# First gather of a graph layer: x loaded transposed, the square root moved, three PSUM banks for the row sums; edges laid out in step order

## The chip, the cores and the metric

The kernel runs on one core of a Trainium2 chip. The metric is device time in microseconds of one execution. Engines are named as in the profile: PE is TensorE, PEld its weight loads, DVE VectorE, ACT ScalarE, POOL GpSimd, SP SyncE.

## The reference, cut to what matters

One layer on N = 6250 nodes of 256 features with E = 200,000 edges, sorted by `dst`: two GAT layers on the normalised x, a linear attention with second-order features on the same normalised x, and a mixture of 8 experts on the result.

```python
def gat_layer(x, W, a_l, a_r, b, src, dst, num_nodes):
    z = (x @ W).reshape(num_nodes, heads, d)
    el, er = einsum('nhd,hd->nh', z, a_l), einsum('nhd,hd->nh', z, a_r)
    e = el[src] + er[dst]
    e = where(e > 0, e, 0.2 * e)
    ex = exp(e - segment_max(e, dst)[dst])
    alpha = ex / segment_sum(ex, dst)[dst]
    return segment_sum(z[src] * alpha[:, :, None], dst) + b
...
xn = layernorm(x)
x = x + gat2(relu(gat1(xn))) + mix(xn)      # gat1: 2 heads of 128; gat2: 1 head of 256
# mix: qkv = xn @ Wqkv.T; q and k normalised per head (8 heads of 32);
#      sums over all nodes of k(i) k(j) v, of k(i) v and of v; then y per query and a projection
x = x + experts(layernorm(x))
```

## The kernel before, in words

Nodes lie in 50 blocks of 128 (`NT`; 49 with nodes), edges in 1563 tiles of 128 (`ET`), padded to `COLS` = 1664 = 13 x 128 (`JT` = 13). A tile whose edges reach into the next block is handled twice, so the gathers go over `STEPS` = 1612 steps: one edge tile and one block of destination nodes each. The stages run one after the other, with a barrier between them:

1. `first_stage` (L161). The edge lists and x are loaded. VectorE, with small matmuls, finds which tile and which block each step has (`tile_of`, `first_node`, `block_of`) and at which edge each node's list begins (`first_edge`, with 50 gathers of rows at L264 and a count per row at L428). x is normalised on ScalarE (L522), transposed on TensorE (L473), copied (`xT`, L527) and projected to z (L481); z goes to memory (`ztab`, L320) one tile at a time, with two buffers (`s_zd`). x goes to `xtab` (L314). In the same stage a copy of `dst` shifted by one to either side is made by way of memory (`window`, `dx`), `src` is split into its low 7 bits and its block (`src_lo`, `far`), and 26 gathers (L271), each pair with transposes (L500) and two copies (L452, L453), bring `src` and `dst` into step order. Eight weight transposes (L507) end the stage.
2. `edge_softmax` (L562), once for each GAT layer (names end in `a` and `b`). First part (L573): `el[src]` is looked up for 98 units of 16 edge tiles: TensorE multiplies one-hot rows (`pick`, L702) with the table in four bf16 matmuls of 128 columns per tile (L649, L652), VectorE reduces a unit with a maximum (L707). The matrix `far` has two rows of ones, written by VectorE (L670), and two rows loaded from memory on ScalarE's queue (L610). Second part (L724): transposes into edge order (L741, L761), scans for `er[dst]` and the segment maximum, leaky ReLU, exponential (L805), stored to memory (L807). Third part (L811): 13 gathers per head bring the exponentials back in step order (L825), each tile is transposed and copied into `T["ex"]` (L842).
3. `gather_and_sum` (L899), the first gather. In each step GpSimd issues an indirect DMA of 128 rows of z (L879, ring of 16), ScalarE scales the row by the two heads' weights (L967, ring of 16), TensorE multiplies with a one-hot matrix (L1013) into one of `NB` = 2 PSUM banks `ps`, VectorE adds the bank to the block in `acc` (L1106). The loop over 49 rounds of 32 steps also carries one tile of the attention through: load of x (L944), normalisation on ScalarE at step 4 (L977), transposes on TensorE at step 9 (L1053), copy on ScalarE at step 12 (L982), projections on TensorE at 14 and 17 (L1058, L1063), norms on VectorE at 19 and 20, square root on ScalarE at 23 (L985), division at 26, features of the keys at steps 1, 5, ... 29, sums over the nodes in four PSUM banks `pK` (L1023) and side sums at step 6 (L1031). After the rounds come the last sums and 48 more steps.
4. `second_projection` (L1461), `edge_softmax` again, then `gather_and_mix` (L1198), the second gather, with the same steps for 256 columns and the queries' part of the attention; `divide_and_add`; `experts`.

The order on each engine is that of the code: an engine that waits in a step does nothing of the steps behind it. The places in the first gather at which ScalarE does:

```python
if n == 4:
    act.wait_ge(s_xl, i * 16 + 16)
    gated(act, "act", s_t, i + 1)
    act.activation(xs[:, :], xk[:, :], ACT.Identity, ...).then_inc(s_xs, 1)
if n == 12:
    act.wait_ge(s_t, i + 2)
    gated(act, "act", s_q, i * 2 + 2)
    act.copy(xT[:, :, :], pT[:, :, :]).then_inc(s_xt, 1)
if n == 23:
    act.wait_ge(s_n2, i + 1)
    act.activation(rt[:, :], nrm..., ACT.Sqrt).then_inc(s_rt, 1)
```

## Time and profile before

| | |
|---|---|
| median of 3 runs | 6482.27 us (6482.05 to 6482.45) |
| profiled execution, its own time | 6481.61 us |
| span of the profiled execution | 6479.6 us |
| granted TensorE clock, mean | 0.922 |
| first stage | 0 to 198 us |
| edge softmax, first layer | 198 to 638 us |
| first gather | 638 to 2852 us |
| second projection | 2852 to 2960 us |
| edge softmax, second layer | 2960 to 3246 us |
| second gather | 3246 to 5283 us |
| division, then experts | 5283 to 6479 us |

The stages are cut at the barriers between them. Within a stage all engines work side by side; the one that sets its length must be looked for in the stage's own waits.

### The profile page before, as it was taken

What the parts mean: (1) busy time and instruction counts of PE and PEld (TensorE: products, weight loads), DVE (VectorE), ACT (ScalarE), POOL (GpSimd) and SP (SyncE); (2) the same over time, 40 slices, a digit from 0 to 9 for tenths busy, and PEclk for the clock granted to TensorE, in tenths of its full rate; (3) what the DMA queues carried; (4) which work ended last, traced back from release to release, by engine and by line L of the source; (5) the groups of instructions that cost most, each with busy time, mean ns of one, the idle gap of its engine ahead of it and who ended that gap; (6) DMA issues with size and microseconds to landing.
All of it is one profiled execution on the core that took longest, in us unless ns stands there. A gap on an engine that the chain in (4) does not pass through costs nothing. (4 is left out here: it accounts for less than half of the span.)

```text
span 6479.6 us, 139542 instructions
## 1 busy us (share of the span) xinstructions
PE 5192.4 (80%) x32853; PEld 3578.8 (55%) x32853; DVE 3683.6 (57%) x7448; ACT 2666.7 (41%) x6829; POOL 3327.4 (51%) x3578
## 2 busy tenths in 40 slices
PE   4693778877887787766678888888888859999999
PEld 3692333333333333336556566656666628888888
DVE  5686666666666666657766656556566562222222
ACT  4000444444444444431045555555555523333333
POOL 4401677777777777733077777777777740000000
PEclk8795899999999999988889999999999969999999
DMA  6551333333333333326533333333333340000000
GB/s 214 127 183 58 99 105 101 102 104 104 101 103 104 103 101 104 104 71 183 174 110 114 114 114 114 114 114 114 114 114 115 114 143 5 5 6 6 5 6 6
DMA packets 292582, 631.35 MB, mean 97 GB/s; under 512 B 80902, under 2 KB 159505, under 8 KB 292410
## 3 DMA queue, kind: packets, MB, share of 16 engines
q0 software_dynamic: 162080, 431.46, 23.6%
q1 hardware_dynamic: 116410, 195.02, 9.1%
q10 hardware_dynamic: 14048, 4.37, 0.6%
q8 instruction: 18, 0.29, 0.0%
q14 instruction: 26, 0.21, 0.0%
HBM read 582.31 MB, written 48.27 MB: 97 GB/s over the span
## 5 line engine op out<-in xcount | busy, mean ns | idle before, releaser
L879 POOL DMA_INDIRECT g_row<-ztab,g_idx x1616 | 1540.8, 953 | 512.5 <-issue 484.9
L879 POOL DMA_INDIRECT w_row<-ztab,w_idx x1616 | 1531.6, 948 | 485.9 <-issue 428.2
L1013 PE MATMUL g_ps<-g_scaled,g_onehot 128*128 128x258 f32 x3232 | 1116.8, 449 | 455.3 <-DVE acc L1106 304.6
L1338 PE MATMUL w_ps<-w_scaled,w_onehot 128*128 128x257 f32 x3232 | 1123.0, 440 | 350.4 <-ACT w_scaled L1270 234.3
L1013 PEld LDWEIGHTS g_ps<-g_scaled,g_onehot 128*128 128x128 f32 x3232 | 564.4, 205 | 1188.6 <-ACT g_scaled L967 594.9
L1270 ACT ACTIVATE w_scaled<-w_row,ex 128x256 f32<-128x256 f32 x1616 | 813.2, 508 | 871.5 <-DMA w_row<-ztab,w_idx 863.9
L1414 DVE TENSOR_TENSOR acc<-acc,w_ps 128x257 f32 x1616 | 682.2, 422 | 764.8 <-PE w_ps L1338 689.7
L1106 DVE TENSOR_TENSOR acc<-acc,g_ps 128x258 f32 x1616 | 683.9, 423 | 717.7 <-PE g_ps L1013 516.3
L967 ACT ACTIVATE g_scaled<-g_row,ex 128x128 f32<-128x128 f32 x3232 | 986.4, 389 | 190.7 <-DMA g_row<-ztab,g_idx 108.7
L1338 PEld LDWEIGHTS w_ps<-w_scaled,w_onehot 128*128 128x128 f32 x3232 | 527.6, 202 | 679.6 <-ACT w_scaled L1270 543.6
L1710 DVE SCALAR_TENSOR_TENSOR acc<-f_pY,f_wt,acc 128x256 f32 (+1 forms) x400 | 175.4, 480 | 842.8 <-PE f_pY L1845 842.8
L1773 ACT ACTIVATE f_h<-f_pH,f_add,f_mul 128x256 f32<-128x256 f32 x800 | 407.8, 560 | 561.2 <-PE f_pH L1824 561.2
L1023 PE MATMUL g_pK<-g_KF,g_vpad 128*97 128x512 f32 (+1 forms) x800 | 483.0, 691 | 2.9 <-DVE g_KF L158 2.9
L1325 PEld LDWEIGHTS w_qY<-KVS,w_QT 128*128 128x128 f32 x3136 | 394.8, 191 | 29.4 <-ACT w_QT L1290 18.0
L1325 PE MATMUL w_qY<-KVS,w_QT 128*128 128x33 f32 x3136 | 386.5, 268 | 0.0
L1824 PE MATMUL f_pH<-f_h,f_w 128*128 128x256 f32 x1600 | 381.8, 381 | 0.6
L1824 PE MATMUL f_pH<-f_xT,f_w 128*128 128x256 f32 x1600 | 379.9, 380 | 0.9 <-ACT f_xT L1779 0.9
L1845 PE MATMUL f_pY<-f_wo,f_h 128*128 128x256 f32 x1600 | 380.5, 381 | 0.0
L1824 PEld LDWEIGHTS f_pH<-f_xT,f_w 128*128 128x128 f32 x1600 | 304.9, 191 | 42.9 <-issue 1.3
L1845 PEld LDWEIGHTS f_pY<-f_wo,f_h 128*128 128x128 f32 x1600 | 300.0, 190 | 47.1 <-issue 8.3
L1824 PEld LDWEIGHTS f_pH<-f_h,f_w 128*128 128x128 f32 x1600 | 300.1, 190 | 45.7 <-issue 6.9
L1311 PE MATMUL w_qT<-ident,w_QF 128*128 128x128 f32 x1764 | 283.8, 286 | 12.2 <-DVE w_QF L158 11.6
(418 smaller groups left out, 6380.2 us busy)
## 6 DMA issues: line engine op xcount, KB each, us to landing
l_loa<-src_lo_d SPq DMA_DIRECT2D x98, 512.0 KB
l_lob<-src_lo_d SPq DMA_DIRECT2D x98, 512.0 KB
g_row<-ztab,g_idx POOLq DMA_INDIRECT x1616
w_row<-ztab,w_idx POOLq DMA_INDIRECT x1616
xtab<-acc SPq DMA_DIRECT2D x1, 6400.0 KB, 28.1
ztab<-zs SPq DMA_DIRECT2D x50, 128.0 KB, 1.7
g_x<-xtab SPq DMA_DIRECT2D x50, 128.0 KB
ztab<-z_zs SPq DMA_DIRECT2D x50, 128.0 KB
```

The lines of the kernel that those rows point to most:

```text
L879: pool.indirect_dma_start(G[n][:, :], None, ztab, bass.IndirectOffsetOnAxis(ap=idx[:, slot, first + n:first + n + 1], axis=0)).then_inc(s_ ...
L967: ins = act.activation(GS[:, m, h * w:h * w + w], G[m][:, h * w:h * w + w], ACT.Copy, scale=T["ex"][:, bass.ds(at + n, 1), h])
L1013: pe.matmul(ps[n % NB][:, :], OH[:, m, :], GS[:, m, :], start=True, stop=True).then_inc(s_mm, 1)
L1023: pe.matmul(pK[h % 4][0:rows, :], values, KF[:, h % KEPT * MAIN:(h % KEPT + 1) * MAIN], start=False, stop=False, skip_group_check=True).th ...
L1106: dve.tensor_tensor(to, to, ps[n % NB][:, :], ALU.add).then_inc(s_add, 1)
L1270: act.activation(GS[:, m, 0:C], G[m][:, :], ACT.Copy, scale=T["ex"][:, bass.ds(at + n, 1), 0]).then_inc(s_gs, 1)
L1325: mm = pe.matmul(flat[:, h * V1:(h + nh) * V1], QT[:, g % 3, c % 4, :], rhs, start=False, stop=c == CH - 1, skip_group_check=True)
L1338: pe.matmul(ps[n % NB][:, :], OH[:, m, :], GS[:, m, :], start=True, stop=True).then_inc(s_mm, 1)
L1414: dve.tensor_tensor(to, to, ps[n % NB][:, :], ALU.add).then_inc(s_add, 1)
L1773: ins = act.activation(h[:, e % 2, c, :], p[e % 2][:, c, :], ACT.Relu, bias=add[:, layer, k:k + 1], scale=mul[:, layer, k:k + 1])
L1824: mm = pe.matmul(p[e % 2][:, m, :], w[:, e, c, m * P:m * P + P], h_of(c), start=c == 0, stop=c == 1)
L1845: mm = pe.matmul(pY[e % 2][:, u, :], h2[:, e % 2, c, u * P:u * P + P], wo[:, e, c, :], start=c == 0, stop=c == 1)
```

## The change

The change touches the first stage, the edge softmax and the first gather.

First gather: x is no longer loaded, normalised and transposed. The first stage stores its transposed normalised tiles in a new table `ntab`, and the first gather loads them straight into `xT`. The projections move to steps 8 and 11, their copies to 9 and 12, the norms to 13 and 14, the square root to 25, the division to 28; side sums to step 5. `ps` has three banks instead of two, `pK` three instead of four.

Edge softmax: `src` and `dst` are brought into step order in the first stage before anything else is derived from them, so the lookup has 101 units (`UNITS` from `STEPS`), the third part is gone, and TensorE and ScalarE transpose the exponentials at the end of the second part. The rows of ones in `far` come from memory. Transposes and copies go by four tiles at once.

First stage: 26 gathers before the 50, `window` gone, neighbours' values by two small DMAs on ScalarE's queue, `src_lo` and `far` stored from ScalarE's queue, `block_of` stored and loaded early, the zero fills of `er1` and `er2` stored early.

```diff
-UNITS = (ET + UA - 1) // UA
+UNITS = (STEPS + UA - 1) // UA
...
+        ntab = dram("ntab", ((TOK + 1) * P, C), F32)
...
@@ first_stage, GpSimd
-                pool.wait_ge(s_dw, 5 * 16)
+                pool.wait_ge(s_dw, 2 * 16)
+                for j in range(JT):
+                    off = bass.IndirectOffsetOnAxis(ap=T["tile_of"][:, j:j + 1], axis=0)
+                    for name, rows_of in (("dst", dst_rows), ("src", src_rows)):
+                        pool.indirect_dma_start(rows_of[:, j * P:j * P + P], None, D[name].rearrange("(t e) -> t e", e=P), off).then_inc(s_ge, 16)
                 for k in range(NT):
...
@@ first_stage, SyncE
+                sp.wait_ge(s_tiles, 1)
+                sp.dma_start(D["block_of"].rearrange("(p c) -> p c", c=JT), brow_i[:, :]).then_inc(s_wb, 16)
+                sp.wait_ge(s_wb, 16)
...
+                        sp.wait_ge(s_xt, i * 2 + (u + 1))
+                        sp.dma_start(ntab[bass.ds(i * (2 * P) + u * P, P), :], xT[:, u, :, :].rearrange("p c n -> p (c n)")).then_inc(s_nt[u], 16)
                         sp.wait_ge(s_zc, i * 2 + (u + 3))
                         sp.dma_start(ztab[bass.ds(i * (2 * P) + u * P, P), :], zs[:, u, :]).then_inc(s_zd[u], 16)
...
@@ first_stage, VectorE
+                dve.wait_ge(s_ge, 2 * JT * 16)
+                ch.inc(dve.tensor_tensor(local..., dst_rows..., bcast(T["first_node"][:, :], P), ALU.subtract))
+                ch.link(dve.tensor_copy(wi[:, :], src_rows[:, :]))
+                dve.sem_inc(s_l, 1)
...
+                for k in range(JS):
+                    a, b = 2 * k, min(2 * k + 2, JT)
+                    dve.wait_ge(s_m, k + 1)
+                    for part, to in enumerate((T["src_of"], T["dst_of"])):
+                        dve.tensor_copy(to[:, :].rearrange("p (r j) -> p j r", j=JT)[:, a:b, :], pp[k % 2][:, 0:b - a, part, :]).then_inc(s_r, 1)
...
@@ first_stage, ScalarE
-                def transposed(j, u):
+                def transposed(j, u, stored=None):
+                    if stored is not None:
+                        gated(act, "act", s_nt[u], stored * 16)
                     act.wait_ge(s_t, j + 3)
                     act.copy(xT[:, u, :, :], pT[u][:, :, :]).then_inc(s_xt, 1)
...
@@ edge_softmax, first part
+                    for row in (0, 32):
+                        sp.dma_start(far[row:row + 1, :, :].rearrange("a r e -> a (r e)"), D["ones"].rearrange("(a e) -> a e", a=1)).then_inc(s_ones, 16)
...
-                    for row in (0, 32):
-                        dve.memset(far[row:row + 1, :, :], 1.0).then_inc(s_rows, 1)
...
@@ edge_softmax, second part, ScalarE (the third part is removed)
-                        act.activation(vP[0][h][:, :], vP[0][h][:, :], ACT.Exp).then_inc(s_exd, 1)
-                        act.wait_ge(s_exd, h * 17 + 1)
-                        act.dma_start(D["ex"][h].rearrange("(p c) -> p c", c=COLS), vP[0][h][:, :]).then_inc(s_exd, 16)
-                        act.wait_ge(s_exd, h * 17 + 17)
+                        act.activation(vP[0][h][:, :], vP[0][h][:, :], ACT.Exp).then_inc(s_exp, 1)
+                        for n in range(h * per, h * per + per):
+                            _, a, b = groups[n]
+                            act.wait_ge(s_xm, n + 1)
+                            act.copy(T["ex"][:, :, h].rearrange("p (r j) -> p j r", j=JT)[:, a:b, :], px[n % 2][:, 0:b - a, :]).then_inc(s_xr, 1)
...
@@ gather_and_sum
-        H, L, NB, KEPT = 2, "a", 2, 4
+        H, L, NB, KEPT, BANKS, SIDES = 2, "a", 3, 4, 3, 2
...
-                    sp.wait_ge(s_xs, i + 1)
-                    sp.dma_start(xk[:, :], xtab[bass.ds(i * P + P, P), :]).then_inc(s_xl, 16)
+                    sp.wait_ge(s_q, i * 2 + 4)
+                    sp.dma_start(flat, ntab[bass.ds(i * P + P, P), :]).then_inc(s_xl, 16)
...
-                        if n == 4:
-                            act.wait_ge(s_xl, i * 16 + 16)
-                            gated(act, "act", s_t, i + 1)
-                            act.activation(xs[:, :], xk[:, :], ACT.Identity, scale=rs[:, bass.ds(i, 1)],
-                                           bias=shift[:, bass.ds(i, 1)]).then_inc(s_xs, 1)
-                        if n == 12:
-                            act.wait_ge(s_t, i + 2)
-                            gated(act, "act", s_q, i * 2 + 2)
-                            act.copy(xT[:, :, :], pT[:, :, :]).then_inc(s_xt, 1)
-                        if n == 23:
+                        if n == 25:
...
-                    gated(pe, "pe", s_add, at + (n + 1))
+                    gated(pe, "pe", s_add, at + (NB + n + 1 - back))
...
-                        if n == 9:
-                            pe.wait_ge(s_xs, i + 1)
+                        if n == 8:
+                            gated(pe, "pe", s_xl, i * 16 + 16)
                             gated(pe, "pe", s_sum, i + 2)
-                            for c in range(2):
-                                mm = pe.transpose(pT[:, c, :], xs[:, c * P:c * P + P], ident[:, :])
-                            mm.then_inc(s_t, 1)
-                        if n == 14:
-                            gated(pe, "pe", s_xt, i + 1)
                             for c in range(2):
                                 mm = pe.matmul(pQ[:, :], xT[:, c, :], wqkv[:, c, 0:2 * C], start=c == 0, stop=c == 1)
                             mm.then_inc(s_q, 1)
-                        if n == 17:
+                        if n == 11:
                             gated(pe, "pe", s_qv, i * 2 + 3)
```

## Rows read from the trace of the kernel before

**Rows 1.** Windows: length, busy us of PE, PEld, DVE, ACT, POOL, clock, DMA, GB/s

```profile
700.00:2700.00 2000.00, 1591.81 (x4891) 752.93 (x4892) 1309.47 (x3006) 942.75 (x3096) 1419.09 (x1525) 0.92 0.36 103
...
638.00:2852.00 2214.00, 1746.70 (x5350) 824.99 (x5350) 1445.68 (x3294) 1031.20 (x3381) 1551.42 (x1667) 0.92 0.36 102
...
3246.00:5283.00 2037.00, 1674.55 (x8916) 1224.86 (x8916) 1221.74 (x2465) 1087.41 (x2253) 1542.74 (x1667) 0.95 0.40 114
```

**Rows 2.** Single tiles: count, ns min/median/max, first and last start in us

```profile
L879 POOL DMA_INDIRECT g_row<-ztab,g_idx x1616: 940/946/1194, 640.3 to 2835.7; - x180
...
L879 POOL DMA_INDIRECT w_row<-ztab,w_idx x1616: 942/946/1175, 3247.3 to 5273.9; - x180
...
L1152 DVE TENSOR_TENSOR g_qn<-g_qkv,g_nrm x49: 417/419/420, 699.6 to 2777.6; 128x256 f32<-128x256 f32 x49
```

**Rows 3.** Waits between 700 and 2700 us: total us, times, longest

```profile
ACT g_xT L982 <- PE g_pQ L1053: 520.3, 46, 12.1
...
ACT g_rt L985 <- DVE g_nrm L1145: 395.3, 46, 8.6
...
PE g_ps L1013 <- DVE acc L1106: 280.4, 350, 1.8
POOL g_idx L870 <- ACT g_scaled L967: 121.4, 46, 3.4
...
ACT g_scaled L967 <- DMA g_row<-ztab,g_idx: 94.4, 182, 0.9
```

**Rows 4.** Costliest groups: count, busy us, mean ns, idle before and its releasers

```profile
L1013 PE MATMUL g_ps<-g_scaled,g_onehot 128*128 128x258 f32 x3232 | 1116.8, 449 | 455.3 <-DVE acc L1106 304.6 <-ACT g_scaled L967 118.0 <-issue 15.0
```

**Rows 5.** Softmax, first part: VectorE's timeline at its start; windows of both layers

```profile
212.99 6.88 DVE L670 MEMSET l_fara<- 1x8192 bf16 x1 [1.76 <-issue]
...
226.25 1.42 DVE L702 TENSOR_SCALAR l_picka<-l_loa,l_owna 128x2048 bf16<-128x2048 bf16 x2
...
230.00:500.00 270.00, 269.59 (x5890) 266.15 (x5889) 227.74 (x183) 0.00 (x0) 29.75 (x27) 1.00 0.56 181
...
2990.00:3140.00 150.00, 138.47 (x5026) 133.71 (x5023) 129.88 (x157) 0.00 (x0) 31.39 (x29) 0.99 0.82 279
```

**Rows 6.** DMA view, 198 to 240 us: busy tenths in 40 slices

```profile
DMA  0798999999940000000000299999999950004917
```

**Rows 7.** Timeline: last exponential and last copy of each layer's weights

```profile
597.13 1.59 ACT L805 ACTIVATE l_P01a<-l_P01a 128x1664 f32<-128x1664 f32 x1 [28.71 <-DVEq L799]
...
637.75 0.43 DVE L842 COPY ex<-x_pa 128x256 f32<-128x256 f32 x1 [2.07 <-PE x_pa L835]
...
3216.06 1.59 ACT L805 ACTIVATE l_P00b<-l_P00b 128x1664 f32<-128x1664 f32 x1 [38.19 <-DVEq L799]
...
3244.89 0.29 DVE L842 COPY ex<-x_pb 128x128 f32<-128x128 f32 x1 [1.47 <-PE x_pb L835]
```

**Rows 8.** Groups of instructions, shapes apart: the nearest transposes and copies

```profile
L741 PE MATMUL m_pt0a<-ident,l_vala 128*128 128x128 f32 x13 | 6.2, 480 | 11.4 <-DVE l_P00a L761 8.1 <-PEq L591 2.4 <-DVE l_P01a L761 0.9
...
L1290 ACT COPY w_QT<-w_qT 128x512 f32<-128x512 f32 x441 | 249.8, 566 | 37.3 <-PE w_qT L1311 36.5 <-issue 0.8
```

**Rows 9.** First stage: timeline of three engines, a DMA's landing, two windows

```profile
43.05 2.22 POOL L264 DMA_INDIRECT ex<-dst_f,row_tile  x1 [34.31 <-DMA window<-e_ends]
...
99.90 2.13 POOL L264 DMA_INDIRECT ex<-dst_f,row_tile  x1 [28.78 <-DVEq L430]
...
83.08 0.37 ACT L534 COPY zs<-p_Z 128x256 f32<-128x256 f32 x1 [34.66 <-DMA ztab<-zs]
...
196.06 0.69 PE L507 MATMUL p_w<-ident,wnat 128*128 128x128 f32 x2 [0.46 <-ACT wproj L559]
...
ztab<-zs SPq DMA_DIRECT2D x50, 128.0 KB, 1.7
...
100.00:120.00 20.00, 19.43 (x84) 12.21 (x84) 10.17 (x8) 18.20 (x56) 15.73 (x15) 1.00 0.44 136
...
60.00:80.00 20.00, 0.00 (x0) 0.00 (x0) 9.36 (x26) 0.00 (x0) 8.49 (x9) 0.50 1.05 370
```

More of the change, by code:

```diff
@@ L218, in first_stage @@
         s_zd = [sem(f"p_z_stored{u}") for u in range(2)]
+        s_nt = [sem(f"p_xT_stored{u}") for u in range(2)]
         rows = E // COLS
@@ L290, in _ @@
                     sp.dma_start(a.rearrange("(p c) -> p c", c=COLS), b[:, :]).then_inc(s_dw, 16)
-                sp.dma_start(D["window"][1:1 + P * COLS].rearrange("(p c) -> p c", c=COLS), df[:, :]).then_inc(s_dw, 16)
-                sp.dma_start(D["window"][0:1].rearrange("(a c) -> a c", a=1), ends[:, 0:1]).then_inc(s_dw, 16)
-                sp.dma_start(D["window"][1 + P * COLS:2 + P * COLS].rearrange("(a c) -> a c", a=1), ends[:, 1:2]).then_inc(s_dw, 16)
+                sp.wait_ge(s_zero, 1)
+                sp.dma_start(D["er1"].rearrange("(p c) h -> p (c h)", c=COLS), zero[:, :]).then_inc(s_ez, 16)
+                for h in range(2):
+                    half = D["er2"][h * P * COLS // 2:(h + 1) * P * COLS // 2, :]
+                    sp.dma_start(half.rearrange("(p c) h -> p (c h)", c=COLS // 2), zero[:, :]).then_inc(s_ez, 16)
+                sp.dma_start(D["ones"].rearrange("(p c) -> p c", p=P), ones_b[:, 0:SLOTS * UA]).then_inc(s_dz, 16)
                 sp.dma_start(wnat[:, 0:6, :], Wqkv.rearrange("(a p) c -> p a c", p=P)).then_inc(s_nw, 16)
@@ L329, in _ @@
                     sp.wait_ge(s_zd[u], PAIRS * 16)
+                    sp.wait_ge(s_nt[u], PAIRS * 16)
             @block.vector
@@ L482, in project, with pairs @@
                     mm.then_inc(s_z, 1)
-                turn(0, 0)
-                with pe.Fori(0, PAIRS - 1) as i:
-                    for u in range(2):
-                        turn(i * 2 + (u + 1), 1 - u)
-                        project(i * 2 + u, u)
+                def pairs(first, last_):
+                    with pe.Fori(first, last_) as i:
+                        for u in range(2):
+                            turn(i * 2 + (u + 1), 1 - u)
+                            project(i * 2 + u, u)
+                turn(0, 0)
+                pairs(0, K)
+                for k in range(JS):
+                    pe.wait_ge(s_l, 1)
+                    if k >= 2:
+                        pe.wait_ge(s_r, 2 * k - 2)
+                    for j in range(2 * k, min(2 * k + 2, JT)):
+                        for a, rows_of in enumerate((src_rows, local)):
+                            mm = pe.transpose(pp[k % 2][:, j % 2, a, :], rows_of[:, j * P:j * P + P], ident[:, :])
+                    mm.then_inc(s_m, 1)
+                pairs(K, PAIRS - 1)
                 turn(NT - 1, 1)
@@ L661, in _ @@
                     for r in range(left):
-                        unit(0, rounds * SLOTS + r, r, rounds * 32)
+                        unit(0, rounds * SLOTS + r, r % SLOTS, (rounds + r // SLOTS) * 32)
                 @block.vector
@@ L737, in _, with weights @@
                 def _(pe):
-                    for n in range(H * JT):
+                    for n, (h, a, b) in enumerate(groups):
                         if n >= 2:
                             pe.wait_ge(s_rd, n - 1)
-                        pe.transpose(pt[n % 2][:, :], val[:, n % JT:COLS:JT, n // JT], ident[:, :]).then_inc(s_mm, 1)
+                        for j in range(a, b):
+                            mm = pe.transpose(pt[n % 2][:, j - a, :], val[:, j:COLS:JT, h], ident[:, :])
+                        mm.then_inc(s_mm, 1)
+                    def weights(h):
+                        pe.wait_ge(s_exp, h + 1)
+                        for n in range(h * per, h * per + per):
+                            _, a, b = groups[n]
+                            if n >= 2:
+                                pe.wait_ge(s_xr, n - 1)
+                            for j in range(a, b):
+                                mm = pe.transpose(px[n % 2][:, j - a, :], vP[0][h][:, j * P:j * P + P], ident[:, :])
+                            mm.then_inc(s_xm, 1)
                     for h in range(H):
@@ L749, in _ @@
                             pe.transpose(pc[:, 0:1], rows_[:, 3, d:d + P], ident[0:1, 0:1]).then_inc(s_mr, 1)
+                            if d == 0 and h:
+                                weights(h - 1)
+                    weights(H - 1)
                 @block.vector
@@ L846 @@
+                        act.activation(vP[0][h][:, :], vP[0][h][:, :], ACT.Exp).then_inc(s_exp, 1)
+                        for n in range(h * per, h * per + per):
+                            _, a, b = groups[n]
+                            act.wait_ge(s_xm, n + 1)
+                            act.copy(T["ex"][:, :, h].rearrange("p (r j) -> p j r", j=JT)[:, a:b, :], px[n % 2][:, 0:b - a, :]).then_inc(s_xr, 1)
+                    act.wait_ge(s_xr, len(groups))
 RING = 16
@@ L1066, in _ @@
                     tile_sums(TOK, n)
-                for n in range(4):
+                for n in range(BANKS):
                     pe.wait_ge(s_kc, n + 1)
@@ L1586, in attention_layers @@
              "src": dram("src_f", (P * COLS,), F32), "dst": dram("dst_f", (P * COLS,), F32),
-             "window": dram("window", (P * COLS + 2,), F32),
-             "block_of": dram("block_of_d", (COLS,), I32),
-             "ex": [dram(f"ex{h}", (P * COLS,), F32) for h in range(2)]}
+             "ones": dram("ones_d", (SLOTS * UA * P,), BF16),
+             "block_of": dram("block_of_d", (COLS,), I32)}
         T = {"node": t("node", [P, NT]), "row_tile": t("row_tile", [P, NT], I32), "first_edge": t("first_edge", [P, NT], I32),
```

322 lines of the change are left out of this document (144 added, 178 removed).

## The prediction

> **What bounds the kernel now.** I read the busy time by stage first. Two stages, the two gathers, hold 4250 of the 6480 us of the span. Both handle 1616 steps, and in each step GpSimd issues one indirect DMA. They differ in length: 2214 us and 2037 us [rows 1]. The first and last starts of the single instructions say why [rows 2]. In the second gather the 1616 issues run from 3247.3 to 5273.9, which is 1.255 us each. One issue takes 0.946 us and 0.30 us lies between two of them, so that 1.25 us is what GpSimd can do: the second gather is bound by it. In the first gather the same issues run from 640.3 to 2835.7, or 1.359 us each. A round of 32 steps there takes (2777.6 - 699.6) / 48 = 43.3 us where GpSimd needs 40.2.
>
> The waits of the first gather name the cause [rows 3]. In the 46.2 rounds between 700 and 2700 us ScalarE waits 520.3 us, 11.3 per round, for TensorE's transposes of the normalised x (at step 12), and 395.3 us, 8.6 per round, for the squared norms from VectorE (the square root at step 23). Its own work is 942.75 / 46.2 = 20.4 us. With 94.4 us for landing rows (2.0 per round) this fills 42.3 of 43.3 us: ScalarE has hardly any slack though it is busy for less than half. GpSimd stands for 121.4 us behind it. TensorE works 34.5 us per round and waits 6.1 for VectorE's sums, with two PSUM banks between them; VectorE works 28.3 us [rows 1, 3].
>
> **The change in the first gather.** It removes ScalarE's normalisation at step 4, its copy at step 12 and TensorE's two transposes. x comes transposed from memory, loaded after the value projection of the tile before, most of a round early. So both waits on the way of ScalarE go: 11.3 us at once, and 8.6 us because the square root now stands at step 25 and its norms are made at step 14, not 20. ScalarE can be no more than 16 steps ahead of TensorE, so it meets that wait only when it is over 11 steps ahead, which a GpSimd-bound round does not allow for long.
>
> What is late next? ScalarE has some 20 us of work in 40. VectorE's 28 fits. TensorE is nearest: 34.5 us of work less 0.5 for the transposes is 34, and if all 6.1 us of waits for VectorE stayed, it would need 40.1, just the 40.2 of GpSimd. The third bank of row sums takes some of these waits away. The side sums, the projections and the norms move to steps 5 to 14 and make the first half of a round heavier for TensorE (15 steps at 2 x 0.35, at most 2 x 0.449 us [rows 4]), but 16 rows of buffer (20 us) stand ahead of it, so the mean counts. I take GpSimd as the bound, at the pace of the second gather: 1615 x 1.2549 = 2026.7 us in place of 2195.4, a gain of 168.7. After the last issue the first gather now needs 2852 - 2836 = 16 us, the second 9; the 48 rows after the key sums come faster with three banks, so I take 12. **First gather: 173 us less.** Bounds: at issue pace 1.2495 and an end of 9 us it is 184; if TensorE paces it at 41.5 us a round it is 173 - 49 x 1.35 = 107.
>
> **The change in the edge softmax, first part (both layers).** Edges are now laid out in step order before the softmax, so the lookup runs over 1612 steps and not 1563 tiles: 101 units instead of 98. A unit is 64 matmuls: 5890 of them in 270 us are 2.93 us a unit in the first layer, 5026 in 150 us 1.91 us in the second [rows 5]. Three more cost 8.8 and 5.7 us. In return two fills on one partition vanish, which stand at the head of the part with 8.6 us from one to the next (6.88 us busy, 1.76 before it), 17.3 us in both layers [rows 5]; the ones come by DMA from memory. That doesn't all come out: the store of `terms` in 16-byte pieces fills the DMA engines in the first ten slices of 1.05 us, until about 209 [rows 6], and the loads of `far` are behind it on ScalarE's queue. VectorE would be ready at 226.25 - 17.3 = 209. I take 15 of the 17.3 (bounds: 17.3, and 10 if the ones and the first rows land 5 us after that store). **6.2 us less in the first layer, 9.3 in the second.**
>
> **The change in the edge softmax, second and third part.** The third part goes: store of the exponentials, 26 (13) gathers back, a transpose and a copy each. From the start of the last exponential to the end of the last copy it is 638.2 - 597.1 = 41.1 us in the first layer, 3245.2 - 3216.1 = 29.1 in the second [rows 7]. In its place stand the exponential (1.6 us), 13 transposes at some 0.44 us (by estimate; the mean is 480 ns with what overlaps [rows 8]), 5.7 us, and 0.6 us for the last copy: 7.9 us. ScalarE's copies of 512 columns (0.566 us [rows 8]) are hidden under four transposes (1.8 us), and the strided writes would have to cost three times that to show. The first head's weights lie under VectorE's scans of the second head. Copies of four tiles at once save some 2 us more, as TensorE's two banks already hold eight tiles when VectorE comes. **35 us less and 23 us less.** If the strided copies took three times as long it would be 3 us less each.
>
> **The change in the first stage.** Now [rows 9]: GpSimd waits for the stored edges and their window until 43.05, does 20 gathers, stands for 28.8 us until 99.90 because VectorE waits for a square root that ScalarE reaches late. ScalarE itself waits 34.7 us, to 83.08, for the first store of z, which is behind the 6.4 MB of `xtab`. Then come 26 more gathers with a transpose and two copies each, and eight weight transposes at 1.15 us end the stage near 197.
>
> After: the window goes, so gathers begin near 37. Without its store and load, and with the index rows stored late, 1.7 MB and 1.3 MB (128 x 1664 elements of 4 bytes twice, of 2 bytes three times) are gone from ahead of `xtab`; at the 370 GB/s at which the engines are full that is 8 us. `xtab` also waits for the small `block_of` store, which empties the queue before it. Stores of z come through near 70, not 83. VectorE has most index arithmetic done by 87. But the tile loop gets a second store per tile, and `xT` of a parity may be written again only when its store has landed. SyncE issues it behind the store of z of the tile before, so two tiles take one tile's work of ScalarE (20 us / 14 = 1.43, from 56 instructions at four a tile [rows 9]), two issues at 0.45 and a landing of 1.7 us: 4.0 us or so with both transfers in flight, against 2.86. Forty-eight tiles from 70 on at 1.95 end at 164; the seven groups of step transposes after tile 20 put some 10 us between, the weights 9 more: 183. The other chain: groups at 106 to 115, then VectorE's marks (four operations 1664 wide, some 7 us), then five groups of row counts, each four operations 1280 wide and 6 us by estimate (eight such, cut at the ends, took 10.2 us between 100 and 120 us), the last three behind 10 gathers of 1.25 us each: 182. **13 us less**; bounds 0, if the loop takes 2.3 us a tile, and 30 if it keeps 1.43.
>
> The Trainium skill (DMA: Bandwidth & Descriptors, Anatomy of one DMA) puts a fixed cost of some 2.0 us on a DMA's completion, bytes at 436 GB/s on top: about 2.3 us by that page as an estimate. The trace has 1.7 us for the same 128 KB and I use that; by the page a tile would take 2.1 us and the stage would save 6 us and not 13.
>
> **Sum.** 173 + 6.2 + 9.3 + 35 + 23 + 13 = 259.5 us. 6479.6 - 259.5 = 6220.1 of span. The profiled execution took 6481.61, 2.0 more than its span, and the median is 0.7 above it: 6222.8, said as **6222 us**. The other stages keep their code.
>
> **The rivals.** (1) TensorE and VectorE pace the first gather: for it speak 34 us of work and the crowded steps 5 to 14; against it, that the second gather runs at GpSimd's pace with TensorE busy 82% and two banks. At 41.5 us a round: 6222 + 66 = 6288. (2) The first stage gives nothing or loses, because of the store chain: at 2.3 us a tile 6236, at 2.7 a tile (a landing of 3 us) 6255. (3) The first gather doesn't move, as the waits of ScalarE only change their name (it waits for VectorE at 25, and GpSimd behind it): the rest remains, 6395. (4) Slower than before: VectorE and TensorE answer one another step by step where the moved work stands. That decides from (259.5 / 49 = 5.3 us) 40.2 + 5.3 = 45.5 us a round, so 1.42 us a step, as long as an unshared bank would make it (0.7 of matmuls, 0.42 of sum, 0.3 of signals): 6500 at 45.9. Against it: the second gather does its steps at 1.255 us with the same sum and two banks.
>
> **How the numbers follow.** The forecast case has 0.68, (1) 0.16, (2) 0.10, (3) 0.04, (4) 0.02. The range goes from 6195 (issue pace, 11 less; 15 less in the first stage) to 6295, which takes in (1) and (2). What a measurement tells from no change is 0.2%, 13 us. Faster 0.97, same 0.01, slower 0.02.
>
> **What would show it.** In the profile after: rounds of 40.2 us; ScalarE's waits only for landed rows; GpSimd's issues 1.255 us apart; no third softmax part, the next stage 8 us after the last exponential began; 101 units; the first stage ending near 184, ScalarE waiting for its stores in the tile loop. The prediction is wrong if GpSimd still waits for ScalarE once a round, or TensorE for VectorE by over 6 us a round.

## The result, and the profile after

The changed kernel takes 6459.78 us (median of 8 runs, 6428.07 to 6467.56), the kernel before 6482.16 us (8 runs, 6479.35 to 6484.89). The ratio is 0.9959, with a 95% interval from 0.9942 to 0.9975: 22 us faster, where 260 were forecast. The profiled execution has a span of 6456.4 us, 23.2 less than before, at a mean granted clock of 0.907 (before 0.922).

Cut at the same marks as before, the stages show where the forecast went. The marks are the store of `terms` (start of a softmax), the first one-hot lookup, the first issue of each gather, the first instruction of the second projection and the first load of the division. Softmax parts 2 and 3 are counted from the last lookup.

| part | before, us | after, us | difference | forecast |
|---|---|---|---|---|
| first stage | 198.2 | 192.8 | -5.4 | -13 |
| softmax a: head, then 98 or 101 units | 28.1, 285.7 | 21.7, 295.8 | -6.4, +10.1 | -15, +8.8 |
| softmax a: parts 2 and 3 | 128.3 | 89.8 | -38.5 | -35 |
| first gather | 2222.1 | 2260.5 | **+38.4** | **-173** |
| second projection | 97.3 | 100.2 | +2.9 | 0 |
| softmax b: head, then units | 27.0, 185.8 | 20.3, 193.6 | -6.7, +7.8 | -15, +5.7 |
| softmax b: parts 2 and 3 | 74.8 | 51.1 | -23.7 | -23 |
| second gather | 2036.3 | 2036.7 | +0.4 | 0 |
| division and experts | 1196.0 | 1193.9 | -2.1 | 0 |

The softmax's units and its parts 2 and 3 are near their terms. The first stage and the two heads of the softmax brought less than half of theirs: everything outside the first gather gave 61.6 us (23.2 of span and the 38.4 that the gather lost) where 86.5 were forecast. The first gather, which should have brought 173 of 260 us, is longer than before. Its windows (same columns as [rows 1]) and single tiles (as [rows 2]):

```profile
700.00:2700.00 2000.00, 1563.52 (x4699) 807.33 (x4697) 1281.38 (x2942) 879.14 (x2941) 1379.86 (x1493) 0.85 0.34 101
```

```profile
L898 POOL DMA_INDIRECT g_row<-ztab,g_idx x1616: 940/946/1353, 600.1 to 2837.2; - x180
...
L1156 DVE TENSOR_TENSOR g_qn<-g_qkv,g_nrm x49: 424/425/426, 657.6 to 2781.5; 128x256 f32<-128x256 f32 x49
```

A round takes (2781.5 - 657.6) / 48 = 44.25 us where before had 43.3, and the granted clock of the stretch is 0.85 where it was 0.92 [rows 1, 2]. The waits between 700 and 2700 us (45.2 rounds) answer to [rows 3]:

```profile
ACT g_scaled L986 <- PE g_ps L1022: 1040.1, 181, 12.5
...
PE g_pK L1032 <- DVE g_KF L159: 213.7, 232, 1.8
POOL g_row L898 <- ACT g_scaled L986: 207.2, 135, 3.1
...
PE g_ps L1022 <- DVE acc L1110: 171.3, 222, 1.4
ACT g_rt L995 <- DVE g_nrm L1149: 79.1, 45, 1.9
...
PE g_ps L1022 <- ACT g_scaled L986: 39.6, 48, 1.3
```

ScalarE lost the wait for transposes (11.3 us a round) and most of that for norms (8.6, now 1.8). In their place it stands 1040.1 / 45.2 = 23.0 us a round for TensorE to free rows of its ring: it waits more than before. TensorE's waits for a free bank fell from 6.1 to 3.8 us a round, as three banks should do it, and 4.7 us appear at a place where [rows 3] has none: in front of the key sums, for the features from VectorE. TensorE's busy time and its waits make (1563.5 + 171.3 + 213.7 + 39.6) / 45.2 = 44.0 of 44.25 us.

TensorE's timeline shows one such place. Here TensorE is at step 31 of a round (key sum of the last head) and 3 of the next:

```profile
1319.09 1.07 PE L1032 MATMUL g_pK<-g_KF,g_vpad 128*99 128x512 f32 x2 [1.58 <-DVE g_KF L159]
1320.16 0.70 PE L1022 MATMUL g_ps<-g_scaled,g_onehot 128*128 128x258 f32 x2
1321.14 1.13 PE L1022 MATMUL g_ps<-g_scaled,g_onehot 128*128 128x258 f32 x4 [0.28 <-DVE acc L1110]
1323.62 0.81 PE L1022 MATMUL g_ps<-g_scaled,g_onehot 128*128 128x258 f32 x2 [1.35 <-DVE acc L1110]
1325.94 1.89 PE L1032 MATMUL g_pK<-g_KF,g_vpad 128*33 128x512 f32 x2 [1.51 <-DVE g_KF L159]
```

VectorE in the same stretch has the features of a head, the normalised keys, two copies and then 1.23 us of one-hot rows:

```profile
1318.27 0.68 DVE L159 TENSOR_TENSOR g_KF<-g_KF,g_numbers 128x512 f32<-128x512 f32 x1
...
1321.68 1.23 DVE L882 TENSOR_TENSOR g_onehot<-g_numbers,dst_of 128x1024 f32<-128x1024 f32 x1 [0.62 <-DVE g_numbers L1166]
...
1325.12 0.68 DVE L159 TENSOR_TENSOR g_KF<-g_KF,g_numbers 128x512 f32<-128x512 f32 x1
```

The key sum follows the features of its head by two steps in the order of the code. Two banks allow TensorE a lead of two steps over VectorE's sums, so it met the features just made. A third bank allows three, and TensorE spends the third step standing at the key sum. The key sum that begins at 1325.94 takes 1.89 us where the one at 1319.09 took 1.07. The windows of 4 us (columns as in [rows 1]) show why: after the stretches with the long waits the granted clock is at its lower level, 0.50, that is 1.2 GHz, and this twice in a round.

```profile
1300.00:1304.00 4.00, 1.80 (x6) 0.60 (x4) 3.21 (x8) 2.38 (x9) 3.09 (x4) 0.95 0.37 107
1304.00:1308.00 4.00, 3.59 (x6) 1.80 (x7) 1.95 (x5) 1.43 (x5) 1.90 (x3) 0.50 0.23 64
1308.00:1312.00 4.00, 4.00 (x12) 2.59 (x11) 2.74 (x6) 0.95 (x4) 3.09 (x4) 0.70 0.40 114
1312.00:1316.00 4.00, 3.22 (x13) 1.80 (x12) 2.86 (x7) 3.83 (x14) 3.01 (x4) 1.00 0.38 109
...
1324.00:1328.00 4.00, 2.49 (x5) 0.43 (x4) 2.54 (x6) 0.00 (x0) 3.09 (x5) 0.51 0.34 98
1328.00:1332.00 4.00, 4.00 (x20) 2.75 (x20) 1.44 (x3) 0.00 (x0) 3.09 (x4) 0.64 0.33 98
```

Before 1304 TensorE was busy for 1.80 of 4 us: VectorE was at the norms of step 14 and the one-hot rows of step 16. Before 1324 it waited for VectorE again, as shown. The kernel before falls to the low level at similar places, but less: in windows of 1 us between 1300 and 1520 us it does so eight times, 34 us in all, six of them for only 3.2 to 3.4 us; the kernel after does it ten times, each for 6.8 us, 68 us in all. Over the whole stretch, with the share at the low level taken as 2 x (1 - clock), it is 2 x 0.15 x 44.25 = 13.3 us a round after and 2 x 0.08 x 43.3 = 6.9 before.

### The profile page after: what moved, and what is told of

It reads as the page before. It is cut to its first block and busy times, and to the rows that moved or that the text cites. A ratio compares the mean times of both kernels' runs of the same rounds, so it can differ in the third digit from the quotient of the medians.

```text
span 6456.4 us, 139866 instructions
## 1 busy us (share of the span) xinstructions
PE 5194.4 (80%) x33132; PEld 3673.9 (57%) x33132; DVE 3654.7 (57%) x7385; ACT 2627.0 (41%) x6743; POOL 3282.8 (51%) x3539
## 5 line engine op out<-in xcount | busy, mean ns | idle before, releaser
L1022 PE MATMUL g_ps<-g_scaled,g_onehot 128*128 128x258 f32 x3232 | 1070.6, 455 | 263.6 <-DVE acc L1110 190.4
L1022 PEld LDWEIGHTS g_ps<-g_scaled,g_onehot 128*128 128x128 f32 x3232 | 651.2, 218 | 822.4 <-issue 417.3
L1032 PE MATMUL g_pK<-g_KF,g_vpad 128*33 128x512 f32 (+2 forms) x800 | 501.2, 714 | 233.8 <-DVE g_KF L159 233.8
L1032 PEld LDWEIGHTS g_pK<-g_KF,g_vpad 128*33 128x33 f32 (+2 forms) x800 | 82.9, 146 | 398.0 <-issue 398.0
```

The costliest lines, as they stand in the source:

```text
L1022: pe.matmul(ps[n % NB][:, :], OH[:, m, :], GS[:, m, :], start=True, stop=True).then_inc(s_mm, 1)
L1032: pe.matmul(pK[h % BANKS][0:rows, :], values, KF[:, h % KEPT * MAIN:(h % KEPT + 1) * MAIN], start=False, stop=False, skip_group_check=True ...
```

## The experiments

Three theories stood at the start. **A**: TensorE and VectorE pace the round, and a wait at the key sums, two steps behind the features, makes the third bank useless. **B**: the moved projections and norms crowd steps 5 to 16, starve TensorE and bring the second dip of the clock. **C**: the third bank is the loss itself. "Round" is measured as above, the clock is that of 700 to 2500 us; the first two lines are the two kernels of the study.

| kernel | banks | places | key sums at | round, us | clock | median, us | ratio to before (95%) |
|---|---|---|---|---|---|---|---|
| before | 2 | old | 3, 7, ... | 43.29 | 0.92 | 6482 | |
| after | 3 | new | 3, 7, ... | 44.25 | 0.85 | 6460 | 0.9959 (0.9942 to 0.9975) |
| e1 | 2 | new | 3, 7, ... | 44.38 | 0.88 | 6489 | 1.0010 (1.0001 to 1.0020) |
| e2 | 3 | old | 3, 7, ... | 41.17 | 0.90 | 6315 | 0.9746 (0.9730 to 0.9762) |
| e3 | 2 | old | 3, 7, ... | 43.74 | 0.91 | 6450 | 0.9950 (0.9933 to 0.9966) |
| e4 | 3 | new | 5, 9, ... | 40.53 | 0.96 | 6281 | 0.9695 (0.9678 to 0.9711) |
| e5 | 3 | old | 5, 9, ... | 40.93 | 0.92 | 6293 | 0.9714 (0.9698 to 0.9730) |
| e6 | 3 | norms old | 3, 7, ... | 42.67 | 0.92 | 6375 | 0.9842 (0.9825 to 0.9858) |
| e7 | 2 | new | 5, 9, ... | 44.39 | 0.88 | 6479 | 0.9999 (0.9989 to 1.0009) |
| e8 | kernel before | old | 5, 9, ... | 44.38 | 0.89 | 6533 | 1.0087 (1.0070 to 1.0104) |
| e9 | 2, idle filled | new | 3, 7, ... | 44.21 | 0.93 | 6479 | 0.9997 (0.9988 to 1.0007) |
| e10 | e4, `terms` late | new | 5, 9, ... | 40.60 | 0.96 | 6293 | 0.9708 (0.9692 to 0.9724) |
| e11 | e5, root at 27 | old | 5, 9, ... | 40.93 | 0.92 | 6298 | 0.9717 (0.9701 to 0.9733) |

**e1, the third bank undone.**

```diff
-        H, L, NB, KEPT, BANKS, SIDES = 2, "a", 3, 4, 3, 2
+        H, L, NB, KEPT, BANKS, SIDES = 2, "a", 2, 4, 3, 2
```

> The kernel after with two PSUM banks for the row sums instead of three, all else of the change kept. In the kernel after, a round of the first gather takes 44.2 us (before 43.3), TensorE waits 4.7 us a round for the features of the key sums (none before) and 3.8 for free banks (6.1 before). Theory A (TensorE and VectorE pace the round together: TensorE stands at each key sum for features that VectorE makes only two steps earlier, so a third bank cannot be used): the waits go back from the key sums to the banks and the round hardly changes, 43.8 to 44.8 us, the whole 6440 to 6490 us. Theory B (the moved projections and norms crowd steps 5 to 16 and make TensorE wait and fall to its low clock twice a round): the third bank softened that, so without it it is slower, 44.5 to 45.5 us a round, 6470 to 6520 us. Theory C (the third bank itself is the loss, because the waits it moves are longer in one piece): back to 43.3 a round, 6415 us.

Measured 44.38 us a round, 6489 us. The waits for features are gone and those for banks back (253.2 us in 40.6 rounds, 6.2 a round). ScalarE's wait for the norms is down to 38.6 us, 1.0 a round, and gained nothing either. A fits best, though B isn't excluded (its range begins at 44.5 us a round, and 6489 us is in both ranges); C falls: in these places the third bank gives 0.13 us a round, nearly nothing, but it takes nothing.

**e2, the old places with three banks.**

```diff
-                    if n == 5:
+                    if n == 6:
                         gated(pe, "pe", s_kf, i * 9 + 2)
...
-                        if n == 8:
+                        if n == 14:
                             gated(pe, "pe", s_xl, i * 16 + 16)
...
-                        if n == 11:
+                        if n == 17:
                             gated(pe, "pe", s_qv, i * 2 + 3)
...
-                    if n == 13:
+                    if n == 19:
                         gated(dve, "dve", s_qv, i * 2 + 4)
...
-                    if n == 14:
+                    if n == 20:
                         ch.link(dve.tensor_reduce(flat, ...))
```

VectorE's additions and copies behind them go from 6, 9 and 12 back to 7, 15 and 18 in the same way.

> The kernel after with side sums, projections, their copies and the norms back in the steps of the kernel before (6; 14 and 17; 15 and 18; 19 and 20), three banks and the loaded x kept, square root at 25, division at 28. Theory A: the pace is set by key sums and features, which stay where they are, so about 43 to 44 us a round, 6400 to 6450 us. Theory B: the second stretch at the low clock goes, 41 to 42.5 us a round, 6310 to 6375 us, granted clock in the first gather back at 0.92 from 0.85. Theory C: 44 us or more, 6450 us or more.

41.17 us a round, 6315 us: B's ranges, and outside A's. The places alone cost 3.08 us a round with three banks, and the third bank is of use here although the key sums still stand two steps behind the features. Yet TensorE's wait for the features is still there, and larger, 5.9 us a round, and the clock came to 0.90, not 0.92:

```profile
PE g_pK L1032 <- DVE g_KF L159: 258.0, 256, 1.8
```

**e3, both undone: of the first gather's change only the loaded x and the late square root are left** (edits of e1 and e2).

> The kernel after with two banks and the old places together: of the change in the first gather only x loaded transposed and the late square root are left (key sums in three banks, not four). ScalarE's two waits of before (11.3 and 8.6 us a round) must be gone or small. If those waits had set the pace, as the prediction took it, a round takes 40.2 to 40.5 us and the whole 6260 to 6280 us. Theory A and B: they were slack behind TensorE and VectorE, and the round stays at 42.5 to 43.5 us, 6375 to 6425 us.

43.74 us a round, slightly more than before, and 6450 us: the prediction's premise is excluded, though A and B had expected 43.5 us and 6425 us at most. Only one of ScalarE's two waits is gone here, the 11.3 us for the transposes, and nothing was gained by it; the wait for the norms is still 6.6 us a round (e1, without it too, has 44.38). ScalarE now stands elsewhere, 17.2 us a round for its ring (41.2 rounds):

```profile
L1156 DVE TENSOR_TENSOR g_qn<-g_qkv,g_nrm x49: 424/425/496, 660.4 to 2759.8; 128x256 f32<-128x256 f32 x49
...
ACT g_scaled L986 <- PE g_ps L1022: 709.8, 124, 10.5
...
PE g_ps L1022 <- DVE acc L1110: 317.7, 354, 1.8
ACT g_rt L995 <- DVE g_nrm L1149: 272.1, 41, 6.8
```

Two small parts of the change stay in e3 and weren't tested alone, the key sums in three banks instead of four and the division at 28. TensorE's busy time speaks against a hidden cost of the first: 1405.45 / 41.15 = 34.2 us a round, where before had 34.5 with the transposes.

Together e1, e2 and e3 give the square: the third bank is worth 2.57 us a round in the old places and 0.13 in the new.

**e4, key sums two steps later.**

```diff
-                    if n == 3:
+                    if n == 5:
                         gated(pe, "pe", s_v, i + 1)
-                    if n % 4 == 3:
-                        key_sums(i, n // 4)
+                    if n % 4 == 1 and n > 4:
+                        key_sums(i, n // 4 - 1)
+                    if n == 31:
+                        key_sums(i, 7)
```

> The kernel after with each key sum but the last two steps later in TensorE's order (steps 5, 9, ... 29 and 31 in place of 3, 7, ... 31); VectorE's features stay at 1, 5, ... 29. So there are four steps between features and key sum and not two. Theory A: TensorE's 4.7 us a round of waits for features go and the three banks become useful, 41 to 42.5 us a round, 6300 to 6375 us. Theory B: the crowding stays, 43.5 to 44.2 us a round, 6425 to 6460 us.

40.53 us a round, 6281 us, more than A expected, and B's answer is excluded. The window, then the tile that gives the round, and the waits of the same 44.4 rounds:

```profile
700.00:2500.00 1800.00, 1414.22 (x4625) 689.16 (x4626) 1260.38 (x2882) 863.34 (x2880) 1363.45 (x1470) 0.96 0.38 110
```

```profile
L1158 DVE TENSOR_TENSOR g_qn<-g_qkv,g_nrm x49: 424/425/487, 654.4 to 2599.8; 128x256 f32<-128x256 f32 x49
...
PE g_ps L1022 <- DVE acc L1112: 182.2, 304, 1.4
...
PE g_pK L1032 <- DVE g_KF L159: 64.9, 44, 1.5
...
POOL g_row L898 <- ACT g_scaled L986: 20.9, 53, 0.9
```

The waits for features are 1.5 us a round, all at the last head, whose key sum still stands two steps behind. One of the two dips is gone (clock 0.96). TensorE's busy time fell from 34.6 to 1414.2 / 44.4 = 31.8 us a round with the same work. GpSimd waits half a microsecond a round: it sets the pace now, as the forecast had it, at 40.53 for 40.2.

**e5, late key sums and old places together.**

> The kernel after with both edits that helped alone: key sums two steps later (round 44.2 to 40.5 us) and projections and norms in the old places (44.2 to 41.2). Theory A and B both real: both waits gone, GpSimd's issues set the pace, 40.2 to 40.4 us a round, the whole 6258 to 6275 us. If one edit only stood in for the other the result is that of the late key sums, 6276 to 6290 us. Not below 6255 us in either case, as GpSimd's 1.2549 us a step is the floor.

40.93 us a round, 6293 us: not the sum of both and not GpSimd's floor, 12 us behind e4. A miss for both readings. Once the key sums are late the new places are no loss; the clock is 0.92 here and 0.96 in e4.

**e6, the norms alone put back.**

```diff
-                    if n == 13:
+                    if n == 19:
                         gated(dve, "dve", s_qv, i * 2 + 4)
...
-                    if n == 14:
+                    if n == 20:
                         ch.link(dve.tensor_reduce(flat, ...))
```

> The kernel after with the norms alone (two instruction groups of VectorE, about 1.9 us together) moved from steps 13 and 14 back to 19 and 20; projections and their copies stay at 8 to 12, key sums at 3, 7, ... If it is the norms next to the one-hot rows of step 16 that starve TensorE and bring the second stretch at the low clock: 41 to 42 us a round, 6310 to 6350 us. If it is the projections that crowd TensorE itself: 43.5 to 44.2 us a round, 6425 to 6460 us.

42.67 us a round, 6375 us, between the two answers: the norms beside the one-hot rows account for 1.58 of the 3.08 us. With them back the clock falls once a round and not twice (five times between 1300 and 1520 us, for 35 us in all). The other 1.5 us belong to what e2 moved besides: the projections at 8 and 11, their copies and the side sums.

**e7, late key sums with two banks** (edits of e1 and e4), and **e8, late key sums in the kernel before.**

> The kernel after with late key sums and two banks. Theory A says that the late key sums help because they let three banks be used, so with two banks most of their gain is gone: 43.5 to 44.4 us a round, 6445 to 6490 us. If the features' wait cost by itself: 41 to 42 us a round, 6310 to 6350 us.

> The kernel before with its key sums two steps later and nothing else. It has two banks and waits of 11.3 and 8.6 us a round on ScalarE. Theory A: TensorE's waits are for the banks there, not for features (none in its trace), so no change within 0.5%, 6450 to 6500 us. If late key sums help without the third bank: 6400 us or less.

e7: 44.39 us a round, as e1; A. The late key sums are worth 3.72 us a round with three banks and nothing with two. e8: 44.38 us a round, 0.9% slower than before, outside what I had expected: with two banks the kernel before loses 1.1 us a round by the same edit. Why it loses is open.

**e9, the idle stretches of e1 filled with work that computes nothing.**

```diff
+                        if n in (0, 1, 2, 14, 15, 16, 17, 30, 31):
+                            pe.matmul(spare[:, 0:P], ident[:, :], ident[:, :], start=True, stop=True)
                         sum_rows(i * ROUND, i * 2, n, NB)
```

> The kernel of e1 (two banks, places of the change; 44.4 us a round, granted clock 0.88 between 700 and 2500 us) with nine more matmuls a round, 128 columns of a constant into a PSUM bank that nobody reads, ahead of the row sums of steps 30, 31, 0, 1, 2 and 14 to 17, where TensorE stands. They add work and compute nothing. If the low clock costs part of the round: the granted clock rises to 0.93 or more and the round is shorter in spite of the work, 43 to 44 us, 6420 to 6470 us. If the low clock only goes with idle time that would be there anyway: the same clock or a higher one, the round the same or longer, 44.4 to 46.8 us, 6488 to 6600 us.

Its window, and that of e1:

```profile
700.00:2500.00 1800.00, 1447.71 (x4970) 788.27 (x4970) 1162.14 (x2646) 790.42 (x2645) 1245.62 (x1346) 0.93 0.35 101
```

```profile
700.00:2500.00 1800.00, 1421.04 (x4221) 681.70 (x4220) 1156.84 (x2636) 788.16 (x2638) 1238.43 (x1340) 0.88 0.35 101
```

Nine matmuls of 0.275 us, 2.5 us a round of added work, and the round is 0.17 us shorter (6479 against 6489 us). The clock rose as the first reading said, the round came out between the two. The time at the low level fell from 10.7 to 6.2 us a round. Added work and yet no longer round fits a low clock that costs: 4.5 us less of it went with the added matmuls and 0.17 us more, at most 2.7 us for 4.5, and less as far as the matmuls lay in waits anyway. The 10 us between the two medians are small, and the intervals of the two ratios overlap, so that the clock costs is likely, not shown. The kernel after has 6.4 us more of it a round than the kernel before; by the same measure (an estimate) up to 3.8 us a round, while its round is longer by 0.96.

**e10, the store of `terms` moved behind the loop over units** (on e4).

```diff
-                    act.dma_start(D["terms"]..., elr[:, :, :]).then_inc(s_tab, 16)
                     act.wait_ge(s_rows, 1)
...
                             load_far(i * SLOTS, r, r)
+                    act.dma_start(D["terms"]..., elr[:, :, :]).then_inc(s_tab, 16)
```

> The kernel of e4 (the change with late key sums, 6281 us) with the store of the attention terms, 6400 pieces of 16 bytes, moved from the head of the edge softmax behind its loop over units, in both layers. Its first lookup waits today until 21.3 us into the stage for a load behind that store, while VectorE is ready 11 us after the start. If the store is what takes the place of the two fills that the change removed: 5 to 10 us less in the first layer and 4 to 9 in the second, 6262 to 6272 us. If the load takes its time anyway: within 3 us of 6281.

6293 us where e4 has 6281, a loss and outside both answers. The head did get shorter: the first lookup starts at 204.7 instead of 214.1 us. But the last starts at 511.7, not 509.2, because the loop's own loads, four units ahead (12 us), now stand behind the same store:

```profile
204.70 1.62 DVE L734 TENSOR_SCALAR l_picka<-l_loa,l_owna 128x2048 bf16<-128x2048 bf16 x2
...
496.10 0.75 DVE L734 TENSOR_SCALAR l_picka<-l_loa,l_owna 128x2048 bf16<-128x2048 bf16 x1 [2.64 <-DMA l_loa<-src_lo_d]
504.07 1.82 DVE L751 TENSOR_REDUCE l_vala<-l_b0a 128x32 f32<-128x1600 f32 x1 [7.22 <-PE l_b0a L686]
```

So the store is what takes the place of the fills, as far as the head goes, and it costs its 10 us wherever loads with little lead are behind it. When the second gather begins e10 is 12.5 us behind e4: 2.4 us come from before the first gather, 4.7 from the first gather, whose code is the same, and 5.4 from between the two.

**e11, e5 with the square root at step 27.**

```diff
-                        if n == 25:
+                        if n == 27:
```

> The kernel of e5 (old places, late key sums, three banks; 6293 us, 40.9 us a round, ScalarE waits 6.5 us a round for the norms at its square root, GpSimd 1.5 us a round for ScalarE) with the square root at step 27 instead of 25. If that wait is what keeps e5 behind e4 (40.5 us a round, wait 1.0 us, its norms being made at 14): the wait falls to about 4 us and the round to 40.4 to 40.7 us, 6270 to 6285 us. If it is slack behind TensorE, no change: 6290 to 6297 us.

40.93 us a round, as e5 (6298 us): the wait at the square root fell (from 6.5 to 5.4 us a round) and it was slack. What keeps e5 behind e4 is open. It goes with 6.5 against 3.2 us a round at the low clock; which of the two is the cause of the other wasn't separated.

e4 is the best version found: 0.9695 of before, 178 us less than the changed kernel, by one short edit.

## Why the prediction was wrong, step by step

**The first gather, -173, is the step that failed**, and within it the first sentence, "the waits of the first gather name the cause". ScalarE's work and waits filled 42.3 of 43.3 us, and I read that as a lack of slack. But so do TensorE's: 34.5 busy, 280.4 / 46.2 = 6.1 for VectorE and 110.7 / 46.2 = 2.4 for ScalarE make 43.0 of 43.3. Work and waits of an engine that runs in order always fill the round. What counts is whom a wait leads back to. ScalarE waited for TensorE's transposes, TensorE for VectorE's sums, VectorE for TensorE's matmuls. Two rows of the same view of the kernel before, which did not stand with [rows 3], should have been read with them:

```profile
DVE acc L1106 <- PE g_ps L1013: 468.7, 429, 2.3
...
PE g_ps L1013 <- ACT g_scaled L967: 110.7, 133, 1.8
```

The loop closes between these two, and ScalarE hangs on it. e3 shows it: its transposes' wait removed, nothing gained.

The following step failed too: TensorE at 34 us of work and at most 6.1 of waits, 40.1, and the crowded steps 5 to 14 without a price, "so the mean counts". In place of the 6.1 came 8.5 (4.7 at the key sums, 3.8 at the banks), and the 34 were 34.6, part of it at 1.2 GHz. The crowded steps alone cost 3.08 us a round (e2), the distance of the key sums 3.72 (e4); the two overlap, as each edit alone comes within 1.0 us of GpSimd's 40.2 and both together bring no more than the better one (e5). Both signs that the prediction named for being wrong came: GpSimd waited for ScalarE 207.2 / 45.2 = 4.6 us a round, and TensorE for VectorE over 6. I counted the third bank as relief for TensorE, and did not ask what TensorE meets next when it is a step further ahead. The answer stood in the code: key sums at steps 3, 7, ..., features at 1, 5, ..., a distance of two. That [rows 3] show no wait there spoke only for a lead of two steps. The distance is not all of it: in the old places the third bank brought 2.57 us a round with the same two steps (e3 to e2). Why the moved work takes so much of that away stays open.

Rival (3), "the waits of ScalarE only change their name", was right in kind, with a chance of 0.04 and 6395 us. It named VectorE at step 25 as the new wait, though, and that is 1.8 us a round; 23.0 are for TensorE at the ring. The gather also lost 38 us, where the rival kept it level. Rival (4), VectorE and TensorE answering one another where the moved work stands, was half of it too: it needed 45.5 us a round to be slower in total and the round came to 44.25. Rival (1) had TensorE and VectorE at 41.5. The objection that spoke against all three, that the second gather runs at GpSimd's pace with two banks, did not carry over: TensorE waits only 11.6 us for its features in the whole stage (the costliest groups before).

Of the clock the prediction said nothing but a bound per instruction. No wait of TensorE here is over 1.8 us, and the granted clock fell twice a round. The Trainium skill (TensorE: Matmul & The Clock Gate, A second HAM failure mode: psum-queue depth-cycling) tells of another kernel in which TensorE idles for a little between groups of matmuls as it cycles through PSUM banks, often enough that the clock goes down and up. The trace agrees with that.

**Lead-in of the softmax, -15 each:** -6.4 and -6.7. VectorE is ready at 203.9 and stands until 214.52 for the first `l_loa`:

```profile
203.87 0.10 DVE L728 MEMSET l_pusha<- 1x50 bf16 x1
214.52 0.75 DVE L734 TENSOR_SCALAR l_picka<-l_loa,l_owna 128x2048 bf16<-128x2048 bf16 x1 [10.55 <-DMA l_loa<-src_lo_d]
```

The prediction saw that the store of `terms` fills the DMA engines and charged it to `far` alone, with 5 us as the worst. The loads of 0.5 MB of `src_lo` on another queue are behind it as well; e10 shows that without the store they come 9.4 us earlier. The Trainium skill (DMA: Bandwidth & Descriptors, Queues, rings and completion order) says that both queues have their rings on the same DMA engines, and that each engine takes turns between the queues packet by packet. The trace agrees in so far as another queue did not get the loads past the store; how the 6400 pieces were served beside the loads no row shows.

**Three more units:** +10.1 and +7.8 us for 8.8 and 5.7, of the right kind and 1.3 and 2.1 us too small.

**Parts 2 and 3, -35 and -23:** -38.5 and -23.7 are close to the forecast, in part by luck. From the exponential's start to the end of the last copy it is now 6.5 us in both layers, estimated at 7.9 (before: [rows 7]):

```profile
591.29 1.59 ACT L857 ACTIVATE l_P01a<-l_P01a 128x1664 f32<-128x1664 f32 x1 [19.40 <-DVEq L851]
...
592.93 1.12 PE L789 MATMUL m_px0a<-ident,l_P01a 128*128 128x128 f32 x4 [15.15 <-ACT l_P01a L857]
...
594.09 1.13 ACT L861 COPY ex<-m_px0a 128x512 f32<-128x512 f32 x1 [1.21 <-PE m_px0a L789]
...
595.27 1.11 PE L789 MATMUL m_px0a<-ident,l_P01a 128*128 128x128 f32 x4 [0.37 <-ACT ex L861]
...
596.25 0.48 PE L789 MATMUL m_px1a<-ident,l_P01a 128*128 128x128 f32 x1
...
597.32 0.46 ACT L861 COPY ex<-m_px1a 128x128 f32<-128x128 f32 x1
```

Two terms missed in opposite ways. Four transposes take 1.12 us together, not 1.8, so all 13 were done in 3.8 us (592.93 to 596.73) and not 5.7. The strided copies take twice the 0.566 us of [rows 8], 1.13, which is as long as their transposes: they are not hidden, and TensorE waited 0.37 us for one.

**First stage, -13:** -5.4. The chain of stores sets the loop as foreseen, and two terms were mis-sized. The first store let ScalarE go on at 75.11, not 70:

```profile
75.11 0.37 ACT L553 COPY xT<-p_T 128x256 f32<-128x256 f32 x1 [28.55 <-DMA ntab<-xT]
...
86.04 0.37 ACT L553 COPY xT<-p_T 128x256 f32<-128x256 f32 x1 [0.82 <-DMA ntab<-xT]
88.02 0.37 ACT L553 COPY xT<-p_T 128x256 f32<-128x256 f32 x1 [0.70 <-DMA ntab<-xT]
```

```profile
ACT xT L553 <- DMA ntab<-xT: 59.8, 37, 28.5
```

And from 121.43 to 180.01 us 28 tiles pass at 2.09 us each, where the prediction went on with 1.95: over 48 tiles that is 6.7 us. Its own terms, 1.43 + 2 x 0.45 + 1.7 us for two tiles, make 2.0 a tile. The median landing is 1.7 us, as before. With the 2.3 us that the prediction took from the Trainium skill (DMA: Bandwidth & Descriptors, Anatomy of one DMA, where the figure is that of DMAs issued by GpSimd) the same sum gives 2.3 a tile as an estimate, and not the 2.1 it stated; the trace's 1.7 is the better one here.

## What to carry to other kernels

An engine's busy time and waits always add up to the round; they tell nothing until each wait is followed to the engine it ends at, and the loop found where two engines wait for each other. Before adding a buffer between those two, look for other pairs of their operations that hold them close together: with the moved work the third bank was worth 0.1 us a round while the key sums stood two steps behind the features and 3.9 with four, and late key sums were worth nothing without it. It isn't the distance alone, as the third bank brought 2.6 us with two steps and the work in its old places. Before moving work into gaps of an engine, look at what the other one does in these steps, since short waits next to one another also brought the clock down here.

## What the runs showed of the hardware

- TensorE's granted clock fell to 1.2 GHz after waits of at most 1.8 us, several of them close together (busy 1.80 of 4 us before 1304). Filling them with 2.5 us of useless matmuls a round raised the granted clock from 0.88 to 0.93 and left the round as long as it was (0.17 us shorter).
- The same row-sum pair of matmuls shows 0.70 us alone and 1.22 at the low clock; TensorE's busy time for the same work was 34.6 us a round at a clock of 0.85 and 31.8 at 0.96. It doesn't follow the clock alone: in e1 it was 1421.04 / 40.56 = 35.0 at 0.88.
- A store of 6400 pieces of 16 bytes (100 KB) on ScalarE's queue held back loads on SyncE's queue by about 10 us, both at the head of a stage and at the end of the loop with four units of lead.
